# Edge loops of a four-layer graph network: eight pairs to an iteration, records in eight slots

## What was changed

Each engine's loop in layers 1 to 3 has 55 iterations of eight pairs in place of 110 of four. The record head and the features of a pair go to one of eight slots, which lie in three tiles that are otherwise idle in these layers, and a slot is loaded again eight pairs later. The gathered rows, the one-hots, the products and the PSUM banks keep four slots. In layers 1 and 3 a record is still two DMAs, head and features. In layer 2 one DMA brings the record's first 26 words, GpSimd sets the rest of the slot to zero before the loop, and TensorE turns all 128 columns of the slot in place of 32; the first matrix of layer 2's network becomes 128 rows high, with zeros where the record has no feature.

```diff
-        rec_in = [mark(f"rec_in{u}", 32 * QP) for u in range(4)]
+        OP = NP // 8
+        PER = 16 if L.n == 2 else 32
+        rec_in = [mark(f"rec_in{u}", PER * OP) for u in range(8)]
...
+        heads = [t[:, 0:G * L.wide].rearrange("p (g r) -> p g r", g=G) for t in slots]
+        features_of = [t[:, 0:P] if L.n == 2 else t[:, 20:148] for t in slots]
...
-                            sp.wait_ge(tp_ready.h, tp_ready.free(i, u, 4))
+                            sp.wait_ge(tp_ready.h, tp_ready.free(i, u, 8))
                             sp.sem_inc(sp_tick, 1)
-                            sp.wait_ge(axes_done.h, axes_done.free(i, u, 4))
+                            sp.wait_ge(axes_done.h, axes_done.free(i, u, 8))
                             sp.sem_inc(sp_tick, 1)
-                        load_records(sp, L, i, u, rec_in[u].h)
...
+                        lo = L.head[0]
+                        sp.dma_start(heads[u], L.ring[i, u, :, :, lo:lo + L.wide]).then_inc(rec_in[u].h, 16)
+                        if L.n != 2:
+                            sp.dma_start(features_of[u].rearrange("p (g r) -> p g r", g=G),
+                                         L.ring[i, u, :, :, L.ef:L.ef + L.efw]).then_inc(rec_in[u].h, 16)
...
-                    with sp.Fori(1, QP) as i:
-                        for u in range(4):
+                    with sp.Fori(1, OP) as i:
+                        for u in range(8):
                             records(i, u)
...
-                    with ac.Fori(0, QP - 1) as i:
-                        for u in range(4):
+                    with ac.Fori(0, OP - 1) as i:
+                        for u in range(8):
                             step(i, u)
...
-                        nc.tensor.transpose(pE[0:EW, :], efr[:, u, 0:EW], ident[:, :]).then_inc(ef_t.h, 1)
+                        nc.tensor.transpose(pE[0:EW, :], features_of[u], ident[:, :])\
+                            .then_inc(ef_t.h, 1)
```

More of the change, by code:

```diff
@@ L100, in sig4, with sig8 @@
             return sig(name, per, steps, 4)
+        def sig8(name, per=1, steps=0):
+            return sig(name, per, steps, 8)
         def mark(name, total):
@@ L122, in build @@
         rec_src_v = rec_src.rearrange("(i u p g) r -> i u p g r", u=4, g=G, p=P)
+        ring_dst_v = rec_dst.rearrange("(i u p g) r -> i u p g r", u=8, g=G, p=P)
+        ring_src_v = rec_src.rearrange("(i u p g) r -> i u p g r", u=8, g=G, p=P)
         X = sb("X", [P, NBX, F])
@@ L145, in build @@
             "os1": (P, 96), "ov1": (P, 32),
-            "fc1_2": (32, P), "fc2_2": (P, 448), "ts2": (P, 128), "tv2": (P, 192),
+            "fc1_2": (P, P), "fc2_2": (P, 448), "ts2": (P, 128), "tv2": (P, 192),
             "os2": (P, 65), "ov2": (P, 32),
@@ L267, in build @@
         blkacc = scratch(2 * NP).rearrange("p (u t) -> p u t", u=2)
+        spare = [vsv.rearrange("p u g f -> p (u g f)"), hw.rearrange("p u g f -> p (u g f)"),
+                 msg.rearrange("p u g f -> p (u g f)")]
+        slots = [t[:, 150 * k:150 * k + 150] for t in spare for k in range(3)][0:8]
         assert o[0] <= PEN and PEN >= 8400 + NBX * F
@@ L283, in build @@
             load(W["fc2_1"][64 * g:64 * g + 64, 224 * g + 128:224 * g + 224], A["L1_gnn_W_fc2"][:, 128:224])
-            load(W["fc1_2"][16 * g:16 * g + 16, 64 * g:64 * g + 64], A["L2_gnn_Wfc1"])
+            load(W["fc1_2"][EA64 * g + EA16:EA64 * g + EA64, 64 * g:64 * g + 64], A["L2_gnn_Wfc1"])
             load(W["fc2_2"][64 * g:64 * g + 64, 224 * g:224 * g + 64], A["L2_gnn_Wfc2"][:, 64:128])
@@ L874, in layer @@
             L.head = (64, 9) if n == 1 else (0, RH)
+            L.ring = ring_src_v if n == 1 else ring_dst_v
+            L.wide = EA64 if n == 2 else L.head[1]
             L.ef, L.efw = {0: (EA16, 16), 1: (0, 64), 2: (EA16, 16), 3: (EA64, 64)}[n]
@@ L892, in edge_loop @@
         def edge_loop(L):
-            rec_in = [mark(f"rec_in{u}", 32 * QP) for u in range(4)]
+            OP = NP // 8
+            PER = 16 if L.n == 2 else 32
+            rec_in = [mark(f"rec_in{u}", PER * OP) for u in range(8)]
             gat_in = [mark(f"gat_in{u}", 32 * QP) for u in range(4)]
[L895 to L908, removed]
+            ef_t = sig8("ef_t", 1, NP)
+            ef_ready = sig8("ef_ready", 1, NP)
+            hid = sig8("hid", 1, NP)
+            hid_ready = sig8("hid_ready", 1, NP)
+            w_ready = sig8("w_ready", 1, NP)
+            w_scaled = sig8("w_scaled", 1, NP if L.y0 is not None else 0)
+            sv_ready = sig8("sv_ready", 1, NP)
+            axes_done = sig8("axes_done", 1, NP)
+            vy_ready = sig8("vy_ready", 1, NP)
+            joined = sig8("joined", 1, NP)
+            crossed = sig8("crossed", 1, NP if L.cross else 0)
+            tp_ready = sig8("tp_ready", 1, NP)
+            summed = sig8("summed", 1, NP)
+            kept = sig8("kept", 1, NP)
             zeroed = mark("sums_zeroed", 1 + 4 * (L.n == 2))
+            padded = mark("slots_padded", 8 * (L.n == 2))
             TW, VS = L.width, L.vs
@@ L912, in edge_loop @@
             EW = G * L.efw
+            heads = [t[:, 0:G * L.wide].rearrange("p (g r) -> p g r", g=G) for t in slots]
+            features_of = [t[:, 0:P] if L.n == 2 else t[:, 20:148] for t in slots]
+            if L.n == 2:
+                EW = P
             products = [tp[:, 0], tp[:, 1], gat.rearrange("p u g f -> p (u g f)")[:, 0:G * TPW].rearrange(
@@ L923, in after, with gathered @@
             def after(i, u, k):
-                return (i, u + k) if u + k < 4 else (i + 1, u + k - 4)
+                return (i, u + k) if u + k < 8 else (i + 1, u + k - 8)
             def last(u, k):
-                return u + k < 4
+                return u + k < 8
+            def gathered(i, u):
+                return (i * 2 + u // 4) * 32 + 32
             with nc.Block() as block:
@@ L953, in _ @@
                             nc.gpsimd.memset(t[:, :, 64 + 384:64 + 385], 1.0).then_inc(zeroed.h, 1)
+                    if L.n == 2:
+                        for t in slots:
+                            nc.gpsimd.memset(t[:, G * L.wide:P], 0.0).then_inc(padded.h, 1)
                     def gather(i, u):
-                        po.wait_ge(rec_in[u].h, rec_in[u].at(i * 32 + 32))
+                        po.wait_ge(rec_in[u].h, rec_in[u].at(i * PER + PER))
                         po.sem_inc(pool_tick, 1)
@@ L962, in gather @@
                             nc.gpsimd.indirect_dma_start(
[L963 to L968, removed]
+                                out=gatx[:, u % 4, g, 0:L.row], out_offset=None, in_=tables[L.n][:, :],
+                                in_offset=IOff(ap=heads[u][:, g, L.idx:L.idx + 1].bitcast(i32), axis=0))\
+                                .then_inc(gat_in[u % 4].h, 16)
+                    with po.Fori(0, OP) as i:
+                        for u in range(8):
                             gather(i, u)
@@ L986, in scaled @@
                             done = nc.scalar.activation(pW[u % 2][:, c], pW[u % 2][:, c], ACT.Copy,
-                                                        scale=rec[:, u % 4, g, L.y0:L.y0 + 1])
+                                                        scale=heads[u][:, g, L.y0:L.y0 + 1])
                         done.then_inc(w_scaled.h, 1)
@@ L991, in axes @@
                         ac.wait_ge(sv_ready.h, sv_ready.done(i, u))
-                        t = products[u]
+                        t = products[u % 4]
                         for g in range(G):
@@ L996, in axes @@
                                 done = nc.scalar.activation(t[:, g, lo:lo + 64], t[:, g, 0:64], ACT.Copy,
-                                                            scale=rec[:, u, g, L.y + k:L.y + k + 1])
+                                                            scale=heads[u][:, g, L.y + k:L.y + k + 1])
                         done.then_inc(axes_done.h, 1)
@@ L1013, in _ @@
                         scaled(0, 0)
-                    with ac.Fori(0, QP - 1) as i:
-                        for u in range(4):
+                    with ac.Fori(0, OP - 1) as i:
+                        for u in range(8):
                             step(i, u)
-                    for u in range(4):
-                        step(QP - 1, u, True)
+                    for u in range(8):
+                        step(OP - 1, u, True)
                 @block.tensor
@@ L1022, in transposed @@
                     def transposed(i, u, first=False):
-                        pe.wait_ge(rec_in[u].h, rec_in[u].at(i * 32 + 32))
+                        pe.wait_ge(rec_in[u].h, rec_in[u].at(i * PER + PER))
                         if not first:
                             pe.wait_ge(hid_ready.h, hid_ready.free(i, u, 1))
-                        nc.tensor.transpose(pE[0:EW, :], efr[:, u, 0:EW], ident[:, :]).then_inc(ef_t.h, 1)
+                        nc.tensor.transpose(pE[0:EW, :], features_of[u], ident[:, :])\
+                            .then_inc(ef_t.h, 1)
                     def hidden(i, u):
```

(41 more changed lines are left out.)

## What the kernel has to compute

```python
w = act(edge_features @ W_fc1) @ W_fc2          # 64 (layers 1, 3) or 16 (layer 2) features -> 64 -> 192 or 224 weights
xs, xv = s[gather_idx], v[gather_idx]           # a node row of 64 scalars and 32 vectors for each edge
out0 = [w0 * xs * y0, w3 * dot(xv, y1)]
out1 = [(w1 * xs) * y1, w2 * xv * y0, w4 * cross(xv, y1)]   # layer 2 has no cross product
agg = segment_sum([out0, out1], scatter_idx, num_segments=N)
```

## Where the time went without the edit

| | before |
|---|---|
| time, median of 3 | 10217.23 us |
| the profiled execution: span of its trace | 11452.3 us |
| mean granted TensorE clock in it | 0.896 |
| TensorE matmul busy | 9344.8 us (82%) |
| VectorE busy | 8777.9 us (77%) |
| ScalarE busy | 6924.1 us (60%) |
| GpSimd busy | 6463.7 us (56%) |
| indirect gathers of layers 1 to 3 (L962) | 2640, 2556.7 us |

### One profiled run, no edit

The page is one execution under the profiler, slowest core; times in us unless marked ns, Lnnn a source line. Parts: engine busy times, 40 slices in busy tenths (PEclk is TensorE's granted clock), DMA queues, the critical chain, the costliest instruction groups (busy, mean ns, idle before and its releaser), DMA issues. The chain is left out here.

```text
span 11452.3 us, 246529 instructions
## 1 busy us (share of the span) xinstructions
PE 9344.8 (82%) x47028; PEld 6371.7 (56%) x47029; DVE 8777.9 (77%) x31527; ACT 6924.1 (60%) x26312; POOL 6463.7 (56%) x9546
## 2 busy tenths in 40 slices
PE   5236438999999999999988888877888888888887
PEld 2113227888888888888864444454333335444445
DVE  5128618999999999999978888854555556999885
ACT  0000027888888888888855555544666665666664
POOL 4660267777777777777535555522545553555551
PEclk7558759999999999999989999976999998999996
DMA  6330121222222222221123333331222233343333
GB/s 234 102 99 0 35 78 36 37 37 37 37 37 37 37 37 37 37 37 32 21 57 83 84 83 84 83 53 41 52 50 51 50 52 68 86 86 86 84 84 55
DMA packets 1597878, 692.02 MB, mean 60 GB/s; under 512 B 1378318, under 2 KB 1469386, under 8 KB 1597642
## 3 DMA queue, kind: packets, MB, share of 16 engines
q0 software_dynamic: 219136, 411.56, 15.3%
q1 hardware_dynamic: 1365416, 274.29, 13.1%
q10 hardware_dynamic: 13218, 4.99, 0.2%
HBM read 515.04 MB, written 171.77 MB: 60 GB/s over the span
## 5 line engine op out<-in xcount | busy, mean ns | idle before, releaser
L962 POOL DMA_INDIRECT shared<-table,rec x2640 | 2556.7, 968 | 2329.8 <-issue 998.3
L1037 PE MATMUL bank<-w_fc,hT 128*128 128x448 f32 x2640 | 1311.8, 580 | 179.3 <-ACT hT L980 100.5
L1045 PE MATMUL bank<-tp,oh 128*128 128x480 f32 (+1 forms) x2640 | 1347.1, 594 | 117.1 <-DVE tp L1121 50.7
L830 POOL DMA_INDIRECT rec_dst<-ACC x784 | 770.4, 983 | 952.6 <-issue 843.5
L996 ACT ACTIVATE tp<-tp,rec 128x64 f32<-128x64 f32 x3960 | 1015.8, 335 | 198.0 <-DVE tp L1092 110.4
L1031 PEld LDWEIGHTS bank<-efT,w_fc 128*128 128x128 f32 (+1 forms) x2640 | 460.4, 194 | 1106.0 <-ACT efT L975 644.2
L1695 ACT ACTIVATE shared<-bank 128x512 f32<-128x512 f32 x1760 | 942.0, 585 | 125.5 <-PE bank L1770 90.9
L1659 POOL DMA_INDIRECT gat<-table,rec x880 | 887.7, 1009 | 220.9 <-issue 202.3
L1646 POOL DMA_INDIRECT rec_src<-ACC x784 | 837.3, 1068 | 199.0 <-issue 191.2
L980 ACT ACTIVATE hT<-bank 128x128 f32<-128x128 f32 x1320 | 365.8, 277 | 954.0 <-PE bank L1031 471.5
L1037 PEld LDWEIGHTS bank<-w_fc,hT 128*128 128x128 f32 x2640 | 510.5, 200 | 763.2 <-issue 529.5
(11 more groups left out here) (275 smaller groups left out, 25646.4 us busy)
## 6 DMA issues: line engine op xcount, KB each, us to landing
shared<-table,rec POOLq DMA_INDIRECT x2640
rec_dst<-tp SPq DMA_DIRECT2D x44, 900.0 KB, 24.3
ACC<-in_attrs SPq DMA_DIRECT2D x56, 637.0 KB
rec_src<-tp SPq DMA_DIRECT2D x44, 730.0 KB
efr<-rec_src SPq DMA_DIRECT2D x440, 64.0 KB
efr<-rec_dst SPq DMA_DIRECT2D x440, 64.0 KB
ACC<-in_attrs SPq DMA_DIRECT2D x196, 130.0 KB
rec<-rec_dst SPq DMA_DIRECT2D x1320, 10.0 KB
```

The lines of the kernel that those rows point to most:

```text
L830: nc.gpsimd.indirect_dma_start(out=rec_dst[:, :], out_offset=IOff(ap=pos_of[0][:, t:t + 1], axis=0), in_=stage[:, u, c, 0:RD], in_offset=None,
L962: nc.gpsimd.indirect_dma_start(out=gatx[:, u, g, 0:L.row], out_offset=None, in_=tables[L.n][:, :], in_offset=IOff(ap=rec[:, u, g, L.idx:L. ...
L1037: nc.tensor.matmul(pW[u % 2][:, 0:448], hT[:, u % 2, :], fc2[:, :], start=True, stop=True)\
L1045: done = nc.tensor.matmul(pS[u][:, 0:TW], oh[:, u, g, :], products[u][:, g, 64:64 + TW], start=g == 0, stop=g == G - 1)
```

## Measured

Faster: a run takes 1.1% less time than it did.

The changed kernel takes 10099.36 us, the median of four runs (10093.77 to 10103.03), beside 10216.51 us for the kernel before: a ratio of 0.9885, with a 95% interval of 0.9873 to 0.9896. It is 117 us faster. The forecast was 9950 us, 267 us faster.

The account below looks back on a forecast made before the run. The prediction took no engine as full and stops at loop turns as holding up the edge loops: 904 us lost, 452 given back by half the turns, about 60% of it (270 us) counted, hence 9950 us, range 9700 to 10190.

Parts of the forecast that it names:

- the record loads: Layers 1 to 3: eight slots take loads off the chain; GpSimd waited 208.4 of 1000 us for records, part of it slack.
- the 270 us: Whole kernel: the gain forecast, about 60% of the 452 us that halving the loop turns would give back.
- That is 904 us over 330 loop turns, 2.7 us a turn.: Edge loops of layers 1 to 3: time lost to stops, 329, 370 and 205 us, charged to the loops' turns.
- the premise that no engine is full: Three edge loops: VectorE busy 1490.75 of 1820, 937.50 of 1620, 1440.42 of 1645 us; TensorE 1521.38, 1355.74, 1387.71.
- 60% of a halved loss: Edge loops: of 452 us about 270 kept, since the profiled execution was 12% longer and some stops lie between ScalarE and TensorE.
- a cost of under 20 us: Layer 2, TensorE: the wider turn adds perhaps 40 ns to a weight load of 104 ns, under 20 us in all.
- second matmul: Layer 2: an added cost if stops came with the number of instructions, about 10240 us; slower by over 0.2% had chance 0.08.

## Afterwards

### Why the prediction was wrong

**Main cause.** The change made the kernel 117 us faster, 10099.36 us instead of 10216.51, and this is three parts of 21, 46 and about 50 us by the timed runs (each known to some 10 to 20 us), of 22, 44 and 45 us by the times of the three loops in the traces. Eight pairs to an iteration alone gave 21 us. Eight record slots, loaded eight pairs ahead, gave 46 us more: with them GpSimd's 208 waits for records in layer 1 (250 us in all where only the iterations had been made longer) are gone, and few gathers come late. The rest is layer 2's first matrix, 128 rows high in place of 32: with that alone on top of the eight slots, the record still in two loads and the transpose of the features still 32 columns wide, layer 2's loop went from 1250.0 to 1195.7 us, against 1201.6 in the changed kernel, and the kernel to 10090.44 us.

**The direction was right, in part by luck.** Faster was forecast, and the two named causes, the loop turns (the steps from one iteration to the next) and the record loads, are both real. But the 270 us were worked out from the loop turns alone, and these brought 21; the slots had no size of their own in the sum, and the 128-row matrix came up only as a cost.

**The step that failed: "That is 904 us over 330 loop turns, 2.7 us a turn."** The forecast took the stops of the loops, some of over 4 us, for the price of loop turns. A loop turn costs a tenth of its figure, 0.27 us in layer 1. The stops were read from a trace with a span of 11452.3 us, while timed runs of the same kernel take 10217. A second trace, with a span of 10213.0 us, has none of the stops of 3 to 5 us. There the premise that no engine is full does not hold either: VectorE is busy for 1409.85 of 1463 us in layer 1 and for 1409.81 of 1454 in layer 3, TensorE for 1231.47 of 1272 us in layer 2. The three loops take 4176 us; at the steps of pairs that neither a loop turn nor a late gather delays, 3.17, 2.77 and 3.17 us, 440 pairs in each layer would take 4008 us. So 168 us were lost and not 904.

Two things swelled the 904. The three loops were 4844 us in the first trace and 4176 in the second: 668 of the 1239 us between the two spans lay in the loops that the forecast was read from. The other 571 us lay ahead of layer 1's loop, and the node passes behind the loops took the same in both traces to within 2 us. What disturbed that execution is not known; in layer 2's loop its granted clock was 0.92 where the second trace has 1.00. And 167 of the 904 us were not in the loops at all: the windows read for layers 1 and 3 reach into the node passes, and of the 198 us behind layer 1's loop VectorE is idle for 127. The forecast took 60% of a halved loss because the trace was 12% too long, as if the surplus were spread evenly; 168 us are 19% of 904.

**Half as many loop turns don't cost half.** In layer 1, VectorE's step over a loop turn has a median of 3.44 us beside 3.17 with four pairs to an iteration, of 3.56 with eight and nothing else changed, and of 3.59 in the changed kernel. So 110 turns of 0.27 us, 30 us, became 55 of 0.42 us, 23 us. That the price "per turn" stays the same was assumed without a row. Before the first product of an iteration VectorE is idle for a median of 0.18 us with four pairs and 0.33 in the changed kernel, and the profile shows nothing that it waits for there; from its branch to that product it takes 1.28 and 1.44 us. The Trainium skill, "Runtime: NRT & Kernel Launch", section "Instruction fetch mechanics", states that a taken branch whose target is outside the two pages held makes the engine fetch before it goes on. That stall is not the price of a loop turn here: from 5450 to 6800 us, in layer 1, no block moves on the instruction queues, neither in the second trace of the kernel before, over about 100 loop turns, nor in the changed kernel's, over about 50.

**The record loads were a larger part than the loop turns.** The forecast took them as partly slack beside the turns. The eight slots gave 46 us, the turns 21.

**The wider transpose was taken for a cost of under 20 us, and the matmul behind it was one of the two largest gains.** The weight load of the transpose did grow, from 97 to 141 ns in two traces, 19 us over 440 pairs, of which at most 6 show in the loop (1201.6 us beside 1195.7). But the forecast looked at the transpose alone and named the "second matmul" behind it only as a cost. With eight slots and 32 rows TensorE was hardly ever idle in layer 2, busy for 1227.21 of 1252 us. The hidden matmuls (those of the first matrix) stood there with 32 rows between sums of 128 rows (the one-hot matmuls that add the products by node), and in none of 321 pairs did the first weight load of the hidden matmuls or of the sum behind them start ahead of its matmul. With 128 rows the sum's load does so in 296 of 338 pairs, by a median of 0.11 us, the stretch from the hidden matmuls to the matmul behind that sum goes from a mean of 1.19 to 1.04 us, and the median step of a pair from 2.77 to 2.60. The Trainium skill, "TensorE: Matmul & The Clock Gate", under "Step-by-step: what each phase is for", states that weight loads are pulled ahead of matmuls in flight when the row groups don't conflict or the load goes to the background buffer, and that the row count does not matter for a load's time. The load's time agrees, 182 ns with 32 rows and 188 with 128; that loads start ahead agrees for neighbours of one height, and which of the two conditions is missing between heights no run here shows. That the change of height is what goes with the late loads, and not 32 rows as such, can be read from the same trace: the second 32-row load, behind a 32-row matmul, starts 0.11 us ahead in all 321 pairs. No run with other heights was made.

**The parts are not independent.** The 128-row matrix alone on the kernel before gave 28 us (10174.02 beside 10201.9), while on top of the loop turns and slots it gave 54 us in layer 2's loop. With four pairs to an iteration and a TensorE that is no longer full, two of four steps are long (2.82 and 2.79 us beside 2.60); with eight pairs, two of eight. While TensorE had no gap, a loop turn hid behind it in part: with eight pairs it adds 0.2 us to the median steps of layer 2 with 32 rows and 0.5 us with 128.

### What to carry to other kernels

Compare the span of a profiled execution with the timed runs before reading a loss from it: where it is a tenth longer, a stop that no row explains may belong to that execution alone, and the step that most iterations take is the better measure. Set the windows at the loop's first and last instruction, so that idle time of the work around it is not counted. In a loop that TensorE fills, a matmul of few rows between tall ones can cost more than the same matmul padded with zeros to full height, as in layer 2 here; read the distance from one matmul's start to the next, not its duration. A longer loop body halves the turns but may raise the price of each, so price the turn from the step over it.

### What was not expected of the hardware

- A hidden matmul pair with 32 rows and the sums behind it take a mean of 1.19 us, with 128 rows, three quarters of them zeros, 1.04 us.
- A loop turn costs VectorE 0.27 us in layer 1 with four pairs in the body, and 0.39 to 0.43 us with eight, though no instruction block is fetched meanwhile.
- One DMA of 104 bytes a record in place of two of 40 and 64 bytes brought nothing that shows once records are loaded eight pairs ahead: 10099.36 us with one (beside 10216.51 for the kernel before), 10097.85 us with two (beside 10214.43).
- Toward a layer's end gathers come late whatever the slots: with eight slots and the split record, seven steps of layer 1 are over 0.6 us too long, and all but the first lie in its last 71 us. Why was not looked into.
